# First pass of a graph layer: stores and attribute loads issued by ScalarE, and every tile of a group gathered by GpSimd

## The diff under test

In the first pass the stores of `m` and, from the fourth load on, the loads of edge attributes are issued by ScalarE. The single-row loads are gone, with their buffer and semaphores, and GpSimd gathers all four tiles of the four groups that had them. `X_FLAT` keeps the number of buffers for the gathered rows of `x` in the large array at 18, so there are still twenty groups of that kind.

```diff
-ROWS_FROM = 2
-ROW_GROUPS = 86
+X_FLAT = 18
...
-        by_row = early((GT - 1) * L)
+        taken[0] = max(taken[0], 2 * NPAD - X_FLAT * GE)
...
+        def load_ea(eng, u):
+
+            if u >= EA_SLOTS:
+                eng.wait_ge(s_eam, EA_GROUPS * (u - EA_SLOTS + 1))
+            a = u * EA_GROUPS * HALF
+            n = min(EA_GROUPS * HALF, GF * HALF - a)
+            eng.dma_start(ea_s[u % EA_SLOTS][:, 0:n], ea_main[:, a:a + n]).then_inc(s_ea[u % EA_SLOTS], 16)
...
-            rows_of_x = [sp.alloc_register(f"row{k}") for k in range(GT)]
-
-            def load_rows(i, n):
-
-                c = GT * by_row_at[i]
-                for p in range(P * n // ROW_GROUPS, P * (n + 1) // ROW_GROUPS):
-                    sp.load(rows_of_x, idx[p:p + 1, c:c + GT])
-                    for k in range(1, GT):
-                        row = sp.snap(rows_of_x[k], min_val=0, max_val=N - 1)
-                        sp.dma_start(by_row[p:p + 1, (k - 1) * L:k * L], P1_d[bass.ds(row, 1), :]).then_inc(s_row[i], 16)
-
-            sp.wait_ge(s_idx, 16)
-            table_written(sp)
             for g in range(NG):
-                u = g // EA_GROUPS + 1
-                if g % EA_GROUPS == EA_GROUPS - 1 and u + EA_SLOTS - 1 < EAU:
-                    load_ea(u + EA_SLOTS - 1)
                 sp.wait_ge(s_m, g + 1)
-                r, w = rows(g), tiles(g) * L
-                sp.dma_start(m_d[g, 0:r, 0:w], m_s[g % M_SLOTS][0:r, 0:w]).then_inc(s_mw[g % M_SLOTS], 16)
...
-                i, n = divmod(g - ROWS_FROM, ROWS_EVERY)
-                if 0 <= i < len(by_row_at) and n < ROW_GROUPS:
-                    load_rows(i, n)
...
-                for k in range(1 if g in by_row_no else tiles(g)):
+                for k in range(tiles(g)):
                     pool.indirect_dma_start(
...
                 act.wait_ge(s_m, g + 1)
+                act.dma_start(m_d[g, 0:r, 0:w], m_s[g % M_SLOTS][0:r, 0:w]).then_inc(s_mw[g % M_SLOTS], 16)
                 if g >= Q_SLOTS:
                     act.wait_ge(s_st, g - Q_SLOTS + 1)
                 act.activation(q_s[g % Q_SLOTS][0:r, 0:w], m_s[g % M_SLOTS][0:r, 0:w], ACT.Square).then_inc(s_q, 1)
+                u = g // EA_GROUPS + 1
+                if g % EA_GROUPS == EA_GROUPS - 1 and u + EA_SLOTS - 1 < EAU:
+                    load_ea(act, u + EA_SLOTS - 1)
...
-                    if g in by_row_no:
-                        dve.tensor_tensor(m_s[s][:, 0:L], ps_m[place_m[g]][:, 0:L], m_s[s][:, 0:L], ALU.add)
-                        dve.wait_ge(s_mw[s], 16 * (g // M_SLOTS))
-                        dve.wait_ge(s_st, g - M_SLOTS + 1)
-                        dve.wait_ge(s_row[by_row_no[g]], 16 * P * (GT - 1))
-                        dve.tensor_tensor(m_s[s][:, L:], ps_m[place_m[g]][:, L:], by_row, ALU.add).then_inc(s_m, 1)
-                    else:
-                        dve.tensor_tensor(m_s[s][0:r, 0:w], ps_m[place_m[g]][0:r, 0:w], m_s[s][0:r, 0:w], ALU.add).then_inc(s_m, 1)
+                    dve.tensor_tensor(m_s[s][0:r, 0:w], ps_m[place_m[g]][0:r, 0:w], m_s[s][0:r, 0:w], ALU.add).then_inc(s_m, 1)
```

More of the change, by code:

```diff
@@ L300, in build @@
         assert max(ahead_at) < GF - 2 and min(ahead_at) >= AHEAD + 1
[L301 to L304, removed]
         rng = sb("rng", [P, 2 * GC])
@@ L365, in build @@
         s_ea = [sem(f"s_ea{i}") for i in range(EA_SLOTS)]
-        s_row = [sem(f"s_row{i}") for i in range(len(by_row_at))]
         s_eam = sem("s_eam")
@@ L501, in load_ranges @@
                                  dst[end - EB:end].rearrange("(g e) -> g e", g=1)).then_inc(s_grp, 16)
[L503 to L508, removed]
             for b in range(NB):
@@ L517, in _ @@
                     if b == min(XL + u, NB - 1):
-                        load_ea(u)
-            rows_of_x = [sp.alloc_register(f"row{k}") for k in range(GT)]
-            def load_rows(i, n):
-                c = GT * by_row_at[i]
-                for p in range(P * n // ROW_GROUPS, P * (n + 1) // ROW_GROUPS):
-                    sp.load(rows_of_x, idx[p:p + 1, c:c + GT])
-                    for k in range(1, GT):
-                        row = sp.snap(rows_of_x[k], min_val=0, max_val=N - 1)
-                        sp.dma_start(by_row[p:p + 1, (k - 1) * L:k * L], P1_d[bass.ds(row, 1), :]).then_inc(s_row[i], 16)
-            sp.wait_ge(s_idx, 16)
-            table_written(sp)
+                        load_ea(sp, u)
             for g in range(NG):
-                u = g // EA_GROUPS + 1
-                if g % EA_GROUPS == EA_GROUPS - 1 and u + EA_SLOTS - 1 < EAU:
-                    load_ea(u + EA_SLOTS - 1)
                 sp.wait_ge(s_m, g + 1)
-                r, w = rows(g), tiles(g) * L
-                sp.dma_start(m_d[g, 0:r, 0:w], m_s[g % M_SLOTS][0:r, 0:w]).then_inc(s_mw[g % M_SLOTS], 16)
                 if g == LOAD:
@@ L1060, in gathered_before @@
             def gathered_before(g):
-                return 16 * sum(1 if i in by_row_no else tiles(i) for i in range(g % M_SLOTS, g + 1, M_SLOTS) if i not in xg_no)
+                return 16 * sum(tiles(i) for i in range(g % M_SLOTS, g + 1, M_SLOTS) if i not in xg_no)
             for g in range(NG):
```

## What the kernel has to compute

```python
h = jnp.maximum(_layernorm(x, axis=-1), 0.0)
row, col = (edge_index[0], edge_index[1])          # source and destination of each edge
h = jnp.concatenate([x[row], bcol[row], edge_attr], axis=1)
h = jax.nn.relu(_bn(h @ W1 + b1, g1, be1))         # batch norm over all the edges
ssum = jax.ops.segment_sum(h, col, num_segments=x.shape[0])
cnt = jax.ops.segment_sum(jnp.ones((h.shape[0],), h.dtype), col, num_segments=x.shape[0])
agg = ssum / jnp.maximum(cnt, 1.0)[:, None]
h2 = jnp.concatenate([x, bcol, agg], axis=1)
h2 = jax.nn.relu(_bn(h2 @ W2 + b2, g2, be2))
return jax.nn.relu(h2 @ W3 + b3)
```

## Where the time went without the edit

| | before |
|---|---|
| time, median of 3 runs | 2825.86 us (2825.68 to 2831.51) |
| profiled execution, its own time | 2834.3 us |
| span in the profile | 2832.6 us |
| mean granted TensorE clock | 0.911 |
| TensorE busy | 2262.5 us (80%) |
| GpSimd busy | 1739.6 us (61%) |
| VectorE busy | 1399.3 us (49%) |
| ScalarE busy | 973.0 us (34%) |
| memory traffic over the span | 261 GB/s |

### Profiler output for the unedited kernel

How to read it: one execution, slowest core, us unless ns; L and a number is a source line. 1 busy time by engine, 2 the same in 40 slices (tenths; PEclk the granted TensorE clock), 3 DMA queues, 4 the chain that set the end, 5 groups by cost and what they waited for, 6 DMA issues and landing times. The chain is left out here.

```text
span 2832.6 us, 39414 instructions
## 1 busy us (share of the span) xinstructions
PE 2262.5 (80%) x12138; PEld 878.9 (31%) x12138; DVE 1399.3 (49%) x2303; ACT 973.0 (34%) x1601; POOL 1739.6 (61%) x1838
## 2 busy tenths in 40 slices
PE   4677768758777777777877778777779999999989
PEld 3322212212222222222222222222143334444449
DVE  6422222353333333333333333332258998998868
ACT  4422222222222222222222222222245555555646
POOL 7777777777777777777777777777732222222210
PEclk9998888978899989888998998899879999999999
DMA  9677777768777777777777777777649999999956
GB/s 283 214 252 242 246 241 248 261 217 290 242 252 248 248 254 245 240 255 246 260 243 240 258 243 246 247 252 246 225 172 330 353 354 339 341 351 337 340 192 171
DMA packets 273158, 741.18 MB, mean 262 GB/s; under 512 B 47735, under 2 KB 101541, under 8 KB 272944
## 3 DMA queue, kind: packets, MB, share of 16 engines
q1 hardware_dynamic: 192224, 526.86, 52.3%
q0 software_dynamic: 77856, 210.89, 25.2%
q10 hardware_dynamic: 2864, 0.86, 0.2%
HBM read 501.63 MB, written 236.81 MB: 261 GB/s over the span
## 5 line engine op out<-in xcount | busy, mean ns | idle before, releaser
L644 POOL DMA_INDIRECT sums<-P_d,late x1569 | 1485.9, 947 | 479.6 <-issue 465.4
L1381 PE MATMUL psum<-late,sums 128*128 128x512 f32 x1660 | 926.7, 683 | 262.7 <-DVE sums L1082 251.3
L1082 DVE TENSOR_TENSOR sums<-psum,sums 128x1024 f32<-128x1024 f32 x392 | 479.1, 1223 | 1283.3 <-DMA sums<-P_d,late 1239.9
L732 ACT ACTIVATE sums<-sums 128x1024 f32<-128x1024 f32 x416 | 438.9, 1055 | 1489.2 <-DVE sums L1082 1457.4
L1381 PEld LDWEIGHTS psum<-late,sums 128*128 128x128 f32 x1660 | 311.7, 209 | 877.9 <-DVE sums L1082 438.8
L1125 DVE TENSOR_TENSOR late<-late,psum 128x1024 f32<-128x1024 f32 (+1 forms) x407 | 482.8, 1213 | 36.6 <-DMA late<-m_d 34.2
L1324 PE MATMUL psum<-sums,ones 128*32 128x512 f32 x830 | 489.6, 675 | 7.5 <-ACT sums L732 7.5
L1325 PE MATMUL psum<-sums,ones 128*32 128x512 f32 x830 | 489.5, 675 | 0.0
L1326 PE MATMUL psum<-sums,ones 128*32 128x512 f32 x830 | 489.5, 675 | 0.0
L1327 PE MATMUL psum<-sums,ones 128*32 128x512 f32 x830 | 489.5, 675 | 0.0
L673 POOL TENSOR_TENSOR late<-dst_f,iota 128x384 f32<-128x384 f32 (+1 forms) x139 | 115.1, 829 | 383.2 <-PE psum L1493 379.0
(11 more groups left out here) (217 smaller groups left out, 1991.8 us busy)
## 6 DMA issues: line engine op xcount, KB each, us to landing
m_d<-sums SPq DMA_DIRECT2D x415, 512.0 KB
late<-m_d SPq DMA_DIRECT2D x406, 512.0 KB, 5.5
sums<-in_ea_main SPq DMA_DIRECT2D x103, 512.0 KB
sums<-P_d,late POOLq DMA_INDIRECT x1569
sums<-P_d SPq DMA_DIRECT2D x1536, 1.0 KB
P_d<-sums SPq DMA_DIRECT2D x24, 512.0 KB, 3.2
nodes<-in_x SPq DMA_DIRECT2D x24, 256.0 KB, 6.6
late<-in_x SPq DMA_DIRECT2D x24, 256.0 KB, 3.2
```

What stands on the lines that cost most here:

```text
L644: pool.indirect_dma_start(out=m_s[s][0:r, k * L:(k + 1) * L], out_offset=None, in_=P1_d, in_offset=bass.IndirectOffsetOnAxis(ap=idx[0:r, G ...
L732: act.activation(q_s[g % Q_SLOTS][0:r, 0:w], m_s[g % M_SLOTS][0:r, 0:w], ACT.Square).then_inc(s_q, 1)
L1082: dve.tensor_tensor(m_s[s][0:r, 0:w], ps_m[place_m[g]][0:r, 0:w], m_s[s][0:r, 0:w], ALU.add).then_inc(s_m, 1)
L1381: ins = pe.matmul(ps_m[place_m[g]][:, 2 * i * L:2 * (i + 1) * L], ea[:, i * P:(i + 1) * P], W1c[:, :], start=True, stop=g not in xg_no, sk ...
```

## A guess before measuring

The prediction took GpSimd's issue of gathers to bound the first pass, with the second pass untouched. It summed 2825.9 + 15.0 + about 0.4 = 2841 us, 8 times in 10 between 2835 and 2848 us.

## On the chip

Run time went up by 0.54%.

| | before | after |
|---|---|---|
| time, median of 10 runs each, measured together | 2831.74 us (2825.68 to 2833.91) | 2845.75 us (2843.00 to 2848.72) |
| ratio | | 1.0054, 95% interval 1.0044 to 1.0064 |
| span of the profiled execution | 2832.6 us | 2837.3 us |
| gathers of the table | 1569 | 1581 |
| first and last gather of the table start | 110.5, 2074.3 us | 111.2, 2088.2 us |

The change makes the kernel slower. The medians differ by 2845.75 - 2831.74 = 14.0 us; the means of the same runs, 2845.72 and 2830.38 us, differ by 15.3 us, and that is the ratio of 1.0054. Its interval stands for 12.5 to 18.1 us.

The account below looks back on a forecast made before the run.

Parts of the forecast that it names:

- The bound: First pass: GpSimd issuing 1569 gathers sets the time, each 1.252 us on the path.
- The cost: First pass: three tiles in each of four groups return to GpSimd, 12 gathers x 1.252 = 15.0 us.
- The relief: Sync engine, first pass: taking work off it is worth nothing, since it bounds nothing.
- The strongest rival: First pass: row loads slow each gather's issue; 20 ns less gives back 32 us, 2809 us; chance of faster 0.06.
- The prediction's own argument against the rival: First pass: the stretch two fifths free of row loads holds 161 gathers in 200 us against 160 before.
- The move: ScalarE, first pass: issuing the stores is nearly free, 0.37 us each; only the last counts, under 1 us.
- The estimated 0.4 us behind the last gather: End of first pass: ScalarE's last store stands ahead of its square, adding about 0.4 us.

## Afterwards

### Why the prediction was right

**The bound: GpSimd sets the pace of the first pass.** Shown. A gather holds its place for 0.947 us and a gap of 0.30 us, and GpSimd did 160 or 161 of them in 200 us from 1500 to 1900 us, before and after. With 48 gathers left out of the changed kernel, the kernel took 59 us less: 1.23 us for each.

**The cost: 12 gathers x 1.252 us = 15.0 us.** These gathers are the main cause of the measured loss, 14.0 us between the medians and 15.3 us between the means. Four groups had three tiles each fetched by the sync engine, and the change gives these 12 tiles back to GpSimd. With only this part done, and the stores and loads still on the sync engine, the kernel took 2841.15 us, ratio 1.0040 (1.0025 to 1.0055), or 7 to 16 us more than before, and the last gather started at 2088.5 us, as after the whole change (2088.2 us) and 14.2 us later than before. With the whole change made and 12 gathers left out, the kernel was back at 0.9997 (0.9988 to 1.0007). In the changed kernel the stretch from the first to the last gather grew by 13.2 us rather than 15.0 us; the remaining 1.8 us is a difference of pace of 1 ns in single executions, 1.2524 against 1.2513 us. In the trace before, 1.0 us of it is one idle time of 1.30 us in place of the usual 0.30 us, and another 0.3 us its longest gather, 1.75 us against 1.49 us after.

**The relief: taking 1536 row loads off the sync engine is worth nothing.** Shown. The strongest rival was that these loads slow GpSimd's issue, and 20 ns a gather would have turned the loss into a gain of some 17 us. Two kernels with these loads (the one before, and the one with only the issue moved) kept a pace of 1.2524 and 1.2515 us a gather. Three kernels without them (the changed one, the one with the stores left on the sync engine, and the one with 12 gathers left out) kept 1.2513, 1.2518 and 1.2514 us. The largest difference is 1.1 ns, where the rival needed 20. The prediction's own argument against the rival, an equal pace in a stretch of 200 us partly free of row loads, was weaker than it looked. The row loads ended at 1827.3 us, which leaves 73 us of that stretch without them; 20 ns on each of the 58 gathers in that time are 1.2 us, one gather more, and that stretch did hold 161 against 160 in the one before it. So the count could not have told the rival from its opposite, and the traces without row loads did. The sync engine had the time to spare. From 300 to 2000 us in the kernel before, its stores waited for VectorE's adds for 610.0 us (in 266 waits, the longest 13.0 us):

```profile
SPq L539 <- DVE sums L1082: 610.0, 266, 13.0
```

So the tiles it fetched were a net gain for the kernel.

**The move: issue by ScalarE is nearly free.** Shown. With only the stores and attribute loads moved, the kernel took 2830.25 us against 2830.2 us of before, ratio 0.9995 (0.9983 to 1.0006). A store takes 0.34 us of ScalarE's queue, the estimate was 0.37 us (a load of edge attributes takes 0.41 us), and ScalarE waits for VectorE's adds anyway, 1346.9 us in all after the change. The estimated 0.4 us behind the last gather came out as 0.2 to 0.4 us: the second pass's loads start 7.7 to 7.9 us after the last gather started where ScalarE issues the stores, and 7.5 us where the sync engine does. The section "Issuing engines are not separate DMA queues" of the Trainium skill's page "DMA: Bandwidth & Descriptors" says that transfers of all issuing engines run on the same 16 DMA engines, and that spreading the issue saves only the sequencer's own time. The measurement agrees: the sequencer that was relieved bounded nothing, and the DMA engines' share from 110 to 2075 us is 0.75 in the profile before and 0.75 with the move alone.

**The time: 2841 us forecast, 2845.75 us measured, range 2835 to 2848.** The forecast added 15.4 us; the measured loss is 14.0 us by the medians and 15.3 us by the means, so that a match to a tenth of a microsecond would be luck. That the time itself came out some 4.5 us above the forecast lies in the base: the forecast started from 2825.86 us, the median of three runs, while ten runs of the same kernel have a median of 2831.74 us. A ratio of 1.0054 on the first base gives 2841.1 us.

### What to carry to other kernels

Find the one sequencer that never waits, count its instructions, and price a change by how many of them it adds; the price per instruction is (last start - first start) / intervals, with the gap in it. A clumsy way of doing a piece of work on an engine with time to spare, here 384 single-row loads for three tiles, can still be a gain if it takes work off the engine that sets the pace. Tidying it away, or relieving an engine that was not the bound, buys nothing back.

### What the runs showed of the hardware

The steadiness of GpSimd's gathers was not expected: six kernels, with the stores on one engine or the other and with or without 1536 row loads, kept a pace of 1.2513 to 1.2525 us over some 1530 to 1580 gathers. The two slowest, 1.2525 and 1.2524 us, each hold a single idle time that the others lack, of 2.2 us and of 1.30 us. The size of the rows hardly enters. These are GpSimd's last gathers of 512-byte rows of `x` and, after a few small instructions, its first gathers of 1024-byte rows of the table, from the timeline of the kernel before (start us, duration us, idle before in brackets):

```profile
104.78 0.94 POOL L619 DMA_INDIRECT late<-in_x,late  x1 [0.30 <-issue]
106.03 0.94 POOL L619 DMA_INDIRECT late<-in_x,late  x1 [0.30 <-issue]
...
111.72 0.95 POOL L644 DMA_INDIRECT sums<-P_d,late  x1 [0.30 <-issue]
112.97 0.95 POOL L644 DMA_INDIRECT sums<-P_d,late  x1 [0.30 <-issue]
```

Twice the bytes, and the same 1.25 us from start to start. The number of rows hardly enters either. All these gathers fetch 128 rows; the last one of the first pass belongs to the tail group and fetches 212500 - 415 x 512 = 20 rows, yet it took 0.91 us (0.90 to 0.91 us in the six traces), behind the same gap of 0.30 us:

```profile
2073.03 0.94 POOL L644 DMA_INDIRECT sums<-P_d,late  x1 [0.30 <-issue]
2074.28 0.91 POOL L644 DMA_INDIRECT sums<-P_d,late  x1 [0.30 <-issue]
```

So GpSimd pays nearly all of the price for the instruction itself. Each trace has only one gather with fewer rows, and row counts between 20 and 128 were not run.

The second pass, in contrast, took between 741.4 and 750.8 us from its first load of `m` to the end in six profiled executions. Why it varies was not settled; the instructions of the pass are untouched by the change and by all experiments. TensorE's granted clock in the first 100 us of this part runs in the same order. It was 0.85 in the kernel before and 0.87 in the kernel with only the issue moved (750.8 and 750.3 us), 0.89 in three kernels (745.2 to 746.6 us) and 0.90 in the changed kernel (741.4 us):

```profile
2081.80:2181.80 100.00, 89.29 (x874) 48.91 (x872) 76.79 (x93) 54.38 (x120) 19.28 (x20) 0.85 0.72 258
2095.90:2195.90 100.00, 90.38 (x910) 49.10 (x908) 81.00 (x99) 57.19 (x126) 20.17 (x21) 0.90 0.75 275
```

The first of these lines is of the kernel before, the second of the changed one. The columns are those of the stretches above. Six single executions do not show that the clock is the cause. The two longest times are also those of the two kernels with single-row loads, but the medians show no gain from dropping these loads: without them and without the 12 gathers the ratio was 0.9997 (0.9988 to 1.0007).
